# Another issue order in a decoder layer's cross attention and its two expert gatings, with fewer filler matmuls

## What was changed

TensorE's order: block 1's probability transposes now come before the second query projection; block 1's return transposes (`x_back(1)`) come before block 3's scores; the second norm's first transposes come before block 2's values and the first logits before block 2's return. Block 2's return transposes write to bank 0 instead of bank 5 and so wait for the scores of block 3 to be consumed; block 3's probability transposes no longer wait for block 2's residual. In the experts, `keys_values` becomes `keys` and `values`; the second half's norm transposes come before the keys of pair 1, and its logits before that pair's values. On ScalarE `out_take(0)` comes before `query_take(1)`, and `out_take(2)` after `n_take(0)` and `x_exp(3)`. `FILL` goes down by 17 matmuls in seven places, and the fill of `x_values(3)` writes to bank 2.

```diff
--- before.py
+++ after.py
@@ -70,7 +70,7 @@
 CONST_SECOND = AT["causal"][0]
 
 
-FILL = {"query0": 0, "S3": 3, "T3": 6, "V2": 2, "V3": 2, "parts0": 2, "norm0": 3, "norm1": 2, "weigh0": 4, "weigh1": 2, "exp": 6, "apT": 2, "weighted": 2, "norm2": 10, "n2T": 2, "gelu": 4}
+FILL = {"query0": 0, "S3": 0, "T3": 2, "V2": 0, "V3": 2, "parts0": 0, "norm0": 1, "norm1": 0, "weigh0": 2, "weigh1": 2, "exp": 6, "apT": 2, "weighted": 2, "norm2": 10, "n2T": 2, "gelu": 4}
 
 SMALL_COLS = 3 * HV + 4 + HV * NS + 4 * E
 
@@ -314,7 +314,7 @@
 
         def back_bank(i):
 
-            return (6, 6, 5, 1)[i]
+            return (6, 6, 0, 1)[i]
 
         XAV, NT = 7, 6
 
@@ -631,8 +631,6 @@
                     pe.wait_ge(s["scan_done"], UNITS)
                     pe.wait_ge(s["g_ready"], HALVES)
                 if i == K - 1:
-
-                    pe.wait_ge(s["x2p_ready"], i)
                     fill("T3", XT_BANK)
                 pe.wait_ge(s["xexp_done"], i + 1)
                 for m in range(2):
@@ -658,7 +656,7 @@
                     fill("V2", NT)
                 if i == K - 1:
                     pe.wait_ge(s["xsub_done"], K)
-                    fill("V3", IDLE)
+                    fill("V3", 2)
 
                 def strips_of(m):
                     pe.wait_ge(s["xpT_ready"], 3 * i + 2 + m)
@@ -684,7 +682,7 @@
                 pe.wait_ge(s["qT_ready"], HALVES)
                 if i:
                     pe.wait_ge(s["x2p_ready"], i)
-                if i == K - 1:
+                if i >= 2:
                     pe.wait_ge(s["xsub_done"], K)
                 pe.wait_ge(s["xo_ready"], i + 1)
                 for k in range(2):
@@ -737,18 +735,18 @@
             x_transposes(0)
             x_values(0)
             x1_transposes(1)
+            x_transposes(1)
             x_query(1)
             x_back(0)
             x_scores(2)
-            x_transposes(1)
             x_values(1)
+            x_back(1)
             x_scores(3)
-            x_back(1)
             x_transposes(2)
+            n_transposes(0)
             x_values(2)
-            n_transposes(0)
+            logits(0)
             x_back(2)
-            logits(0)
             x_transposes(3)
             x_values(3)
             x_back(3)
@@ -771,7 +769,7 @@
                                    start=True, stop=True)
                 mm.then_inc(s["rwb_psum"], 1)
 
-            def keys_values(g):
+            def keys(g):
                 hf, pair = divmod(g, EP)
                 pe.wait_ge(s["xe_ready"], g + 1)
                 for i in range(2):
@@ -780,6 +778,9 @@
                                    start=(e == 0), stop=(e == E - 1), skip_group_check=True)
                 if pair == EP - 1:
                     mk.then_inc(s["k_psum"], 1)
+
+            def values(g):
+                hf, pair = divmod(g, EP)
                 for i in range(2):
                     e = 2 * pair + i
                     for k in range(KH):
@@ -788,6 +789,10 @@
                                         start=(e == 0 and k == 0), stop=(e == E - 1), skip_group_check=True)
                 mv_.then_inc(s["xe_used"], 1)
 
+            def keys_values(g):
+                keys(g)
+                values(g)
+
             pe.wait_ge(ld["qkv"], 48)
             pe.wait_ge(s["sel_ready"], 2)
 
@@ -798,11 +803,12 @@
             fill("weigh0", IDLE)
             keys_values(0)
             spread_weights(2)
-            keys_values(1)
+            n_transposes(1)
+            keys(1)
             spread_weights(3)
-            n_transposes(1)
+            logits(1)
+            values(1)
             keys_values(2)
-            logits(1)
             keys_values(3)
             weights_t(1)
 
@@ -1465,15 +1471,15 @@
             x_take(0)
             x_exp(1)
             x1T_take(1)
+            out_take(0)
             query_take(1)
-            out_take(0)
             x_take(1)
             out_take(1)
             x_exp(2)
             x_take(2)
-            out_take(2)
             n_take(0)
             x_exp(3)
+            out_take(2)
             gate_exp(0, KH)
             x_take(3)
             out_take(3)
```

## What the kernel has to compute

```python
# cross attention, then the norm of the residual
scores = einsum('bhqd,bhkd->bhqk', wq, wk) / sqrt(8) - (1 - mask) * 1e9 - causal
out = einsum('bhqk,bhkd->bhqd', softmax(scores), wv)
x = layernorm(x + out)
# expert attention: a second norm, gating, keys and values of all experts
n1 = layernorm(x, ln1_w, ln1_b)
logits = normalize(n1) @ normalize(sim) - sigmoid(gates)      # 8 experts
gated = relu(logits)                                          # the top 2 where none is active
rw = softmax(where(mask > 0, gated, -inf))
k = einsum('btc,ech,bte->bth', n1, k_proj, rw)
v = einsum('btc,ech,bte->bth', n1, v_proj, rw)
```

## Where the time went without the edit

| | |
|---|---|
| median of 3 runs | 189.69 us (189.29 to 190.12) |
| the profiled execution's own time | 188.56 us |
| its span, slowest core (core 1) | 186.8 us (184.5 to 186.8 over the cores) |
| PE busy (TensorE matmul) | 139.9 us, 75% |
| DVE busy (VectorE) | 122.0 us, 65% |
| ACT busy (ScalarE) | 69.5 us, 37% |
| POOL busy (GpSimd) | 68.9 us, 37% |
| mean granted TensorE clock, core 1 | 0.941 |

### One profiled run, no edit

One profiled execution on the slowest core, in us unless ns is written; L12 is line 12 of the kernel. 1 busy time (PEld: TensorE's weight loads), 2 busy tenths in 40 slices (PEclk: granted clock), 3 DMA queues, 4 the chain that ended last, 5 costly groups with the idle time before them and its releaser, 6 DMA issues.

```text
span 186.8 us, 2475 instructions; the slowest of 8 cores (184.5 to 186.8 us)
## 1 busy us (share of the span) xinstructions
PE 139.9 (75%) x879; PEld 89.1 (48%) x879; DVE 122.0 (65%) x222; ACT 69.5 (37%) x158; POOL 68.9 (37%) x65
## 2 busy tenths in 40 slices
PE   6799893757656676857776779968699389989960
PEld 5588581323222224522326364545278358937650
DVE  0373799999999999999999360864621754024273
ACT  2032878572738665530223423353102022142210
POOL 1058007999775555566531000340150810000231
PEclk9999998799999999999999955999879969999998
DMA  3999910000000000000000000000000000000000
GB/s 65 259 255 271 262 49 0 0 2 2 4 0 0 0 0 0 0 2 0 0 4 0 0 4 0 2 0 4 0 0 0 0 4 0 0 0 0 4 0 16
DMA packets 9518, 5.63 MB, mean 30 GB/s; under 512 B 840, under 2 KB 9173, under 8 KB 9506
## 3 DMA queue, kind: packets, MB, share of 16 engines
q1 hardware_dynamic: 9506, 5.47, 11.4%
HBM read 5.40 MB, written 0.07 MB: 29 GB/s over the span
## 4 chain that ended last, share of the span: by engine, by line
DVE 40%; PE 39%; issue 8%; ACT 4%; POOL 3%; DMA 3%; SPq 1%; DVEq 1%; POOLq 0%
DVE states L1028 18%; DVE ps L1002 11%; PE ps L779 4%; PE ps L403 4%; PE ps L422 4%; PE ps L786 4%; PE ps L669 3%; DMA x<-in_x 3%; PE ps L641 2%; PE ps L678 2%; PE ps L770 1%; PE ps L415 1%; POOL soft L1566 1%; ACT soft L1435 1%; PE ps L618 1%
## 5 line engine op out<-in xcount | busy, mean ns | idle before, releaser
L524 PE MATMUL ps<-prod,const 128*128 128x512 f32 x60 | 31.1, 642 | 8.3 <-POOL prod L1566 8.3
L1566 POOL TENSOR_TENSOR prod<-states,c_rep 128x1024 f32<-128x1024 f32 x10 | 23.5, 2348 | 17.9 <-ACT c_rep L1387 10.4
L1577 POOL TENSOR_TENSOR rstd<-var_eps,minus_half 128x2 f32<-128x2 f32 (+1 forms) x6 | 3.9, 655 | 65.0 <-DVE var_eps L1060 65.0
L1028 DVE TENSOR_TENSOR_SCAN states<-decay,ps 128x1024 f32<-128x1024 f32 x11 | 25.1, 2286 | 1.2 <-DVE ps L1010 1.0
L1002 DVE TENSOR_TENSOR ps<-du,ps 128x1024 f32<-128x1024 f32 x16 | 19.6, 1227 | 1.0
L524 PEld LDWEIGHTS ps<-prod,const 128*128 128x128 f32 x60 | 10.7, 198 | 19.8 <-POOL prod L1566 10.9
L1368 ACT ACTIVATE decay<-delta,neg_a 128x255 f32<-128x255 f32 x44 | 18.6, 495 | 1.0 <-DVE delta L958 1.0
L403 PE MATMUL ps<-pick_bf,ident_bf 128*128 128x512 bf16 x52 | 15.6, 422 | 1.3 <-DVE x2p L1145 1.3
L501 PE MATMUL ps<-bc_parts,sel 96*128 96x256 bf16 x32 | 6.1, 271 | 12.6 <-DVE ps L1002 12.6
L1566 POOL TENSOR_TENSOR prod<-states,xT 128x1024 f32<-128x1024 f32 x5 | 11.7, 2347 | 6.6 <-DVE states L1028 6.6
L501 PEld LDWEIGHTS ps<-bc_parts,sel 96*128 96x128 bf16 x32 | 2.4, 97 | 22.7 <-issue 22.7
(11 more groups left out here) (236 smaller groups left out, 271.7 us busy)
## 6 DMA issues: line engine op xcount, KB each, us to landing
w<-in_L_ffn_w SPq DMA_DIRECT2D x2, 512.0 KB, 8.2
early<-in_L_attn_conv_k SPq DMA_DIRECT2D x1, 512.0 KB, 5.5
w_k<-in_L_ffn_k_proj SPq DMA_DIRECT2D x1, 512.0 KB, 6.7
w_v<-in_L_ffn_v_proj SPq DMA_DIRECT2D x1, 512.0 KB, 8.2
w_q<-in_L_ffn_q_proj SPq DMA_DIRECT2D x1, 512.0 KB, 8.7
w_o<-in_L_ffn_o_proj SPq DMA_DIRECT2D x1, 512.0 KB, 8.3
const<-in_consts SPq DMA_DIRECT2D x1, 258.0 KB, 5.3
x<-in_x SPq DMA_DIRECT2D x2, 128.0 KB, 4.1
```

Source lines behind the costliest of these rows:

```text
L524: mm = pe.matmul(bank(y_bank(hf)), ident, products_of[u][:, HV * i:HV * (i + 1), :], start=(m == 0 and i == 0), stop=(m == PAIRS - 1 and i ...
L1028: dve.tensor_tensor_scan(states[:, u % 2].rearrange("p q t -> p (q t)"), decay[u % 3].rearrange("p q t -> p (q t)"), d_bu.rearrange("p q t ...
L1566: pool.tensor_tensor(products_of[u].rearrange("p (n h) t -> p n h t", n=2), states[:, u % 2].rearrange("p (n h) t -> p n h t", n=2), c_rep ...
```

## Timing with the edit

Faster: a run takes 5.7% less time than it did.

The changed kernel takes 179.22 us (median of 6 runs, 177.34 to 179.66) against 189.32 us for the kernel before in the same session (6 runs, 188.33 to 190.12): 10.1 us less between the medians; the ratio of the times is 0.9434, 95% interval 0.9393 to 0.9474. The forecast was 182.8 us, range 179.5 to 186.5: right in direction, 3.2 us short of the gain (it gave 6.9 us), and the time fell just under the range.

The account below looks back on a forecast made before the run. No engine is full; TensorE, issuing in order, sets the pace as blocks pass through TensorE, ScalarE and VectorE. Gains of 4.5 + 3.4 = 7.9 us, less 1, give 6.9 us: predicted 182.8 us, range 179.5 to 186.5.

Parts of the forecast that it names:

- The order takes 4.5 us out of cross attention: Cross attention: moved transposes and removed waits bring the last return transpose about 4.5 us before the old 131.08 us.
- The costs I had added: Cross attention: block 2's output copied about 1.2 us later, after block 3's exponential; block 3's copies behind the first gating's exponential.
- The second gating gives 3.4 us: Second gating, from a spread to the weights' transposes: 7.6 us instead of 11.0, all on the path to the end.
- I take off 1 us, because fewer fillers leave gaps in which the clock may fall: Deduction from the summed gain: seventeen fillers fewer leave more gaps for clock falls, 1 us, leaving 6.9 us.
- At worst two new slow stretches, near 191 us: TensorE on the chain: two new half-clock stretches, each costing nearly 5 us, ending near 191 us; slower overall given 0.07.
- The rival, that the fillers were the gain: Experiments' rival: seventeen fillers on the chain, 3.7 to 7.6 us, most of the gain; no chance given.

## Review

### Why the prediction was right in direction and short in size

**The main cause.** The time fell by 10.1 us (189.32 to 179.22 us, ratio 0.9434, interval 0.9393 to 0.9474) because the new order puts ready work where TensorE used to wait, and this acts twice: the waits leave the chain, and TensorE's clock drops to half behind them less often. Taking seventeen fillers off the chain added about 2 us. On the median core the stretch from the mixer's output projection to the end got 12.5 us shorter. I cut it into three stages: cross attention, up to the last return transposes; gating, with the first half's experts, up to the transposes of the second half's weights; and the tail. Each cause can be sized from kernels that had one part and not another:

| | cross attention | gating and first half's experts | tail | sum |
|---|---|---|---|---|
| order and waits | 2.73 | 2.64 | 0 | 5.4 |
| seventeen fillers fewer | 0.85 | 1.24 | 0 | 2.1 |
| clock no longer halved | 1.70 | 1.64 | 1.66 | 5.0 |
| measured, median core | 5.28 | 5.52 | 1.66 | 12.5 |

Cross attention: 28.55 us in the old form, 25.82 in the new order with the old fillers, 24.97 in the new kernel, all at full clock; the clock's 1.70 is the old median, 30.25, less 28.55. Gating: the old order with the new fillers took 15.68 us at full clock but for the idle stretch at its end, the new order with the old fillers 14.28, the new kernel 13.04; so order is 15.68 - 13.04, fillers are 14.28 - 13.04, and the clock's 1.64 is what is left of the old 18.56 (no core of the old kernel went through that stage at full clock). The tail is shown directly, below. The clock's 1.70 is that of one execution: in two kernels with the old cross attention and the old fillers (one with only the experts' order changed, one with only filler matmuls put into an idle stretch behind it) the median core took 29.11 and 29.28 us, 0.6 and 0.7 above full clock. That the new order keeps the clock up in cross attention is firmer than its size: on 16 of 16 cores it stood at 1.00 right through the stage (the new kernel, with few fillers and with all), against 10 of 32 in four kernels with the old order. In gating the order is not enough: with all fillers seven of eight cores of the new order still had a slow stretch, in the new kernel two. Fillers cost 1.29 us in the old cross attention at full clock and 0.85 in the new, so the split between order and fillers is good to about 0.4 us.

**"The order takes 4.5 us out of cross attention": right mechanism, mixed size.** On cores at full clock the stage shrank by 3.6 us, fillers included. All of it is an earlier start of block 3's probability transposes: 23.93 us behind the output projection before, 20.35 after, and 4.62 us from there to the last return transposes in both. TensorE on core 2 before:

```profile
97.92 1.13 PE L558 MATMUL ps<-w_out,gT 128*128 128x128 f32 x8 [0.54 <-DVE v_diag L1089]
...
120.56 1.45 PE L403 MATMUL ps<-pick_bf,ident_bf 128*128 128x512 bf16 x6 [1.27 <-DVE x2p L1145]
121.85 1.04 PE L641 MATMUL ps<-const,xp 128*128 128x128 f32 x8
...
126.47 0.41 PE L691 MATMUL ps<-const,xo 128*128 128x128 f32 x2 [0.60 <-ACT xo L1444]
```

and on core 3 after:

```profile
100.14 1.13 PE L558 MATMUL ps<-w_out,gT 128*128 128x128 f32 x8 [0.54 <-DVE v_diag L1095]
...
120.49 1.04 PE L639 MATMUL ps<-const,xp 128*128 128x128 f32 x8
...
125.11 0.41 PE L689 MATMUL ps<-const,xo 128*128 128x128 f32 x2 [0.59 <-ACT xo L1450]
```

Of it 1.6 us had been won when the first logits ended; 2.0 us came behind them, where block 3 had waited for block 2's residual and then run six fillers, now two. Putting that one wait back, alone, cost 1.33 us of the stage; putting block 1's transposes back, alone, cost 1.3 us. Block 2's transposes, which I had put 1.7 us earlier, came 0.6 us earlier at full clock (14.67 to 14.11 us behind the projection). I had walked through a core that was at half clock for ten microseconds, and kept that stretch in the new order. On that core, core 1, the stage shrank by 7.65 us, from 32.63 to 24.98, and block 2's transposes came 4.6 us earlier.

The costs I had added, a later copy of block 2's output and block 3's copies behind the gating's exponential, were there, but didn't bind. On core 1 block 3's exponential ended at 119.88 us and the copy behind it at 120.16, just before the return transposes of block 2 were issued at 120.30 with no idle time ahead of them. The gating's exponential ended at 122.18 us, before block 3's last transposes did (122.23).

**"The second gating gives 3.4 us": right in mechanism, 0.4 us less in size.** From the spread of the weights of pair 2 to the weights' transposes of the second half I expected 7.6 us instead of 11.0. On a core at full clock it took 8.0 us, so the gain was 3.0: the logits ended 2.9 us after that spread instead of 2.5, and the gating's chain behind them took the 5.1 us it had taken before. TensorE on core 3 after:

```profile
130.14 0.39 PE L768 MATMUL ps<-rwT,sel 24*128 24x256 bf16 x2
...
132.48 0.58 PE L713 MATMUL ps<-ones,nsq 128*128 128x1 f32 x4
...
138.16 0.28 PE L721 MATMUL ps<-ident_bf,rw_parts 128*24 128x128 bf16 x2 [0.58 <-DVE rw_parts L1210]
```

With the experts' order changed alone, the kernel took 184.7 us against 190.9 for the kernel before beside it (ratio 0.9685, 0.9574 to 0.9797), and TensorE's idle time before the weights' transposes fell from 3.2 to 0.58 us.

**The way from cross attention to that spread: a term put at nothing.** The sum has no entry for it, but from the last return transposes to the spread of pair 2 the median core took 7.5 us before and 5.0 after. On the two cores that passed it at full clock with all fillers it was 5.9 us. So four fillers fewer gave 0.9 us, and 1.6 was a slow stretch that all eight cores of the old kernel had there.

**"I take off 1 us, because fewer fillers leave gaps in which the clock may fall": the step that failed.** The sign was wrong, and this is where most of the miss came from. The clock gave about 5.0 us back on the median core. I had booked the gaps that the cut fillers would leave, and not those that the new order closes. In the old order the fear was borne out: with the seventeen fillers taken out and nothing else, the median core's tail took 38.3 us instead of 37.1, with more time at half clock. The rows were in the old trace: 3.22 us of idle time, and behind it fillers, keys and values at a granted clock of 0.65 (150 to 154 us), in a tail where the diff changes nothing. That tail took 37.14 us before and 35.48 after. With twelve filler matmuls put into the idle stretch of the old kernel, and nothing else, it took 35.44 to 35.52 us on all eight cores, while the transposes behind the gap came no earlier. So the standing still caused the half clock. In cross attention no wait was that long. Before the clock fell on core 1 at 107 us, its waits on other engines since 100 us were 1.05, 0.47 and 0.84 us. TensorE on core 1 before:

```profile
101.72 0.42 PE L669 MATMUL ps<-soft,v_diag 128*32 128x128 f32 x8 [1.05 <-ACT soft L1435]
...
104.37 0.70 PE L571 MATMUL ps<-x1T,x_wq 128*128 128x256 f32 x2 [0.47 <-ACT x1T L1391]
105.91 0.41 PE L691 MATMUL ps<-const,xo 128*128 128x128 f32 x2 [0.84 <-ACT xo L1444]
...
107.34 1.97 PE L641 MATMUL ps<-const,xp 128*128 128x128 f32 x8
```

Core 2 had the same three waits, kept 1.00, and ran the same eight transposes in 1.09 us:

```profile
106.59 1.09 PE L641 MATMUL ps<-const,xp 128*128 128x128 f32 x8
```

So the waits go with the fall and don't decide it: three of eight cores fell there. Over one execution of each of eight kernels, the clock fell between 104 and 116 us on 14 of 40 cores with block 1's transposes in the old place and on 1 of 24 with them in the new one. The Trainium skill, page "TensorE: Matmul & The Clock Gate", section "A second HAM failure mode: psum-queue depth-cycling", tells of short idle moments between groups of matmuls letting the clock swing between its two levels in another kernel. This case's traces agree as far as they go: behind such waits the clock went from 1.00 to 0.50 and back on these cores.

**"At worst two new slow stretches, near 191 us": it didn't happen.** Six of eight cores ran the changed kernel from 98 to 158 us at 1.00. Two, cores 1 and 4, kept one slow stretch between 127 and 134 us, which on core 1 made the gating stage 2.8 us longer (15.80 against 13.04) and so made it the slowest core.

**The rival, that the fillers were the gain.** It holds in part: they stood on the chain and cost 2.1 us at full clock. But taking them out of the old order gave 190.14 us beside 190.93 (three of four runs at 189.86 to 190.44, one at 185.62, below every run of the old kernel), so the whole time doesn't size it; its waits stayed, and the tail behind them grew from 37.1 to 38.3 us; the new order with all of them took 181.46 us against the same 190.93 (ratio 0.9521, 0.9418 to 0.9624).

**What stays open.** Why the slow stretch between 127 and 134 us still comes on two cores, and why the same order with the old fillers shows it on seven of eight. It isn't the fillers alone: with the few fillers and one wait put back four of eight cores had a slow stretch in the gating stage, and with block 1's transposes put back six of eight. The median gain of 12.5 us is not all in the kernel's time, because the slowest core counts. The traces don't separate chance from a cause in the start of cross attention, which moved by 2.17 us on core 1 in code that the diff leaves alone. The clock's 1.6 us in the gating stage is a remainder; in the new order with all fillers, four cores with one slow stretch of the same length took 15.79 to 15.97 us there against 14.28 on the one without, which is 1.5 to 1.7 us and agrees.

### What to carry to other kernels

Where TensorE stands still for a few microseconds, or for many short waits in a row, price the stretch behind it too: if its rows are slower than the same rows elsewhere, closing the wait can give both back, here 5.4 us of order and up to 5.0 us of clock on the median core. Size a change on a core whose clock is 1.00 in that stage, and book the slow stretches as a term of their own. And fillers that sit on the chain are a price (here 2.1 us for seventeen): put work that is ready into the gap first, and fillers only where TensorE would wait anyway.

### What the runs showed of the hardware that I had not expected

- More fillers did not mean a steadier clock. With the new order and all seventeen fillers seven of eight cores fell to 0.50 somewhere between 127 and 137 us; with seventeen fewer, two of eight did. These are counts from one execution of each, and no run shows that the fillers were the cause. Timeline of core 7 with the fillers:

```profile
128.20 0.58 PE L768 MATMUL ps<-rwT,sel 24*128 24x256 bf16 x2 [0.87 <-DVE prod L1246]
128.71 1.89 PE L403 MATMUL ps<-pick_bf,ident_bf 128*128 128x512 bf16 x4
130.39 1.91 PE L777 MATMUL ps<-prod,w_k 128*128 128x256 f32 x4
```

and of core 3 of the changed kernel:

```profile
127.54 0.37 PE L768 MATMUL ps<-rwT,sel 24*128 24x256 bf16 x2 [0.87 <-DVE prod L1246]
127.84 0.61 PE L403 MATMUL ps<-pick_bf,ident_bf 128*128 128x512 bf16 x2
128.29 1.03 PE L777 MATMUL ps<-prod,w_k 128*128 128x256 f32 x4
```

  The wait ahead is the same, 0.87 us; four fillers at half clock took 1.89 us, two at full clock 0.61. Which cores fall in which stretch changes from core to core of one run, though all run the same program.
- In the old kernel's cross attention the clock fell on three of eight cores, at 106 to 107 us, behind waits none of which was longer than 1.05 us.
- In the mixer, between 13 and 33 us, the clock stood at 0.81 for 8 to 15 us on all eight cores of six kernels' executions and on none of two others', in code that all eight kernels share. What set it off is open.
